# Five of the eight batches in a hardware loop, with a semaphore increment behind some waits, in a fused attention and feed-forward kernel

**Profile.** How to read it: one execution, slowest core, us unless ns; L and a number is a source line. 1 busy time by engine, 2 the same in 40 slices (tenths; PEclk the granted TensorE clock), 3 DMA queues, 4 the chain that set the end, 5 groups by cost and what they waited for, 6 DMA issues and landing times.

```text
span 411.5 us, 10277 instructions
## 1 busy us (share of the span) xinstructions
PE 386.1 (94%) x3500; PEld 347.8 (85%) x3500; DVE 290.7 (71%) x1036; ACT 284.8 (69%) x873; POOL 304.4 (74%) x417
## 2 busy tenths in 40 slices
PE   7587987989999999999999999999999999889996
PEld 7576875969899898989899888988898989768995
DVE  2857686677976789477976688477966685567654
ACT  3487696577884878477975879487966796477132
POOL 4299889478985799759976799569965898477243
PEclk9889996999999999999999999999999999989999
DMA  7572601000100110010000110011000010000000
GB/s 225 198 299 105 211 20 45 12 2 2 29 2 15 41 30 0 2 53 4 28 1 16 40 30 2 1 53 30 2 2 20 9 27 2 14 15 25 2 27 25
DMA packets 13058, 17.15 MB, mean 42 GB/s; under 512 B 2384, under 2 KB 11344, under 8 KB 12880
## 3 DMA queue, kind: packets, MB, share of 16 engines
q1 hardware_dynamic: 12432, 15.78, 11.8%
q10 hardware_dynamic: 576, 0.73, 0.5%
HBM read 14.41 MB, written 2.10 MB: 40 GB/s over the span
## 4 chain that ended last, share of the span: by engine, by line
PE 74%; POOL 11%; DVE 5%; issue 4%; ACT 2%; DMA 2%; POOLq 1%; SPq 0%; DVEq 0%
PE G_ps L1093 16%; PE G_ps L1095 14%; PE G_ps L1094 14%; PE S_ps L1190 11%; PE O_ps L1223 10%; PE T_ps L1205 8%; POOL score L476 4%; POOL score L515 3%; DMA wkv_raw<-in_wkv 2%; POOL bias L465 1%; POOL y_l L506 1%; PE G_ps L1113 1%; DVE score L927 1%; PE T_ps L1231 1%; ACT wq_h L682 1%
## 5 line engine op out<-in xcount | busy, mean ns | idle before, releaser
L644 ACT ACTIVATE score<-score,neg_max 128x129 f32<-128x129 f32 (+1 forms) x256 | 113.3, 447 | 10.8 <-DVE neg_max L927 10.1
L476 POOL TENSOR_TENSOR score<-maskrow,bias 128x386 f32<-128x386 f32 x128 | 119.0, 952 | 1.7
L927 DVE CUSTOM_DVE_ANT_0 score<-S_ps,score 128x129 f32<-128x129 f32 (+1 forms) x256 | 76.2, 353 | 40.2 <-PE S_ps L1190 40.0
L515 POOL TENSOR_SCALAR score<-score,rdenom 128x128 f32<-128x128 f32 (+1 forms) x128 | 68.2, 544 | 27.7 <-DVE rdenom L935 26.3
L653 ACT ACTIVATE score<-score,rdenom 128x128 f32<-128x128 f32 (+1 forms) x128 | 51.1, 448 | 29.0 <-DVE rdenom L935 29.0
L1205 PE MATMUL T_ps<-ident,score 128*128 128x128 f32 x384 | 54.2, 278 | 7.5 <-POOL score L515 7.4
L1205 PEld LDWEIGHTS T_ps<-ident,score 128*128 128x128 f32 x384 | 43.7, 143 | 10.1 <-issue 9.0
L1223 PE MATMUL O_ps<-pT,v_live 128*64 128x256 f32 (+1 forms) x512 | 51.3, 345 | 0.0
L644 ACT ACTIVATION_READ_ACCUMULATOR score<-score,neg_max 128x1 f32 x256 | 48.5, 190 | 0.0
L1190 PE MATMUL S_ps<-k_h,q_h 64*128 64x130 f32 (+1 forms) x256 | 43.0, 332 | 5.4 <-DVE neg_max L927 3.6
L1223 PEld LDWEIGHTS O_ps<-pT,v_live 128*64 128x64 f32 x512 | 33.0, 142 | 15.5 <-issue 5.5
(11 more groups left out here) (112 smaller groups left out, 1123.7 us busy)
## 6 DMA issues: line engine op xcount, KB each, us to landing
xs<-in_x SPq DMA_DIRECT2D x8, 256.0 KB, 2.9
scratch<-in_q SPq DMA_DIRECT2D x4, 512.0 KB, 3.3
scratch<-in_s SPq DMA_DIRECT2D x4, 512.0 KB, 5.2
scratch<-in_x SPq DMA_DIRECT2D x8, 256.0 KB, 2.7
out_rows<-out_sb SPq DMA_DIRECT2D x16, 128.0 KB, 1.7
bias<-in_bias_rows SPq DMA_DIRECT2D x1, 1544.0 KB, 7.9
scratch<-in_wo SPq DMA_DIRECT2D x2, 512.0 KB, 3.7
bias<-in_bias_rows SPq DMA_DIRECT2D x1, 772.0 KB, 9.8
```

What stands on the lines that cost most here:

```text
L476: g.tensor_tensor(score[:, h % RING, :], maskrow[:, :], bias[:, h, :], ALU.subtract).then_inc(score_bias, 1)
L515: i = g.tensor_scalar(score[:, s, c:c + w], score[:, s, c:c + w], rdenom[:, s, qt:qt + 1], 1.0, ALU.mult, ALU.mult)
L644: a.activation(score[:, s, c:c + w], score[:, s, c:c + w], ACT.Exp, bias=neg_max[:, s, qt:qt + 1], scale=-1.0, accum_out=denom[:, s, qt:qt ...
L927: v.tensor_tensor_reduce(out=score[:, s, c:c + w], in0=S_ps[i][:, s0:s0 + w], in1=score[:, s, c:c + w], scale=1.0, scalar=3.0e38, op0=ALU. ...
```

**Old kernel.**

| what | value |
|---|---|
| median of the runs | 413.3 us (411.91 to 415.3) |
| profiled execution, its own time | 413.3 us |
| its span | 411.5 us |
| instructions | 10277 |
| TensorE matmul busy | 386.1 us (94%) |
| VectorE / ScalarE / GpSimd busy | 290.7 / 284.8 / 304.4 us (71 / 69 / 74%) |
| granted TensorE clock, mean | 0.979 |

**Reference program.**

```python
xn = layernorm(x, g_in)                                   # x: 8 x 256 x 256
q = (xn @ Wq).reshape(b, n, 16, 64).transpose(0, 2, 1, 3) * 64 ** -0.5
k, v = split(xn @ Wkv)                                    # one head of 64, a null key and value in front
sim = einsum('bhid,bjd->bhij', q, k) + bias               # causal mask, and a mask per batch
attn = softmax(sim)
a = layernorm((attn @ v) @ Wo, g_out)                     # heads merged: 1024 -> 256
h = layernorm(a) * ln_gamma + ln_beta
z = silu(h @ dequant(fc1) + fc1_bias) @ dequant(fc2) + fc2_bias
out = x + (a + 0.5 * z)
```

**Patch.**

`batches` calls `batch` with Python integers for -1, 0, 1, 7, 8 and 9, and runs batches 2 to 6 as a hardware loop (`Fori`) on each engine, with `b` in a register; each threshold that depends on `b` is then computed there. `gate` adds an instruction that increments a semaphore on which nothing waits, behind the waits of six functions, in all batches.

```diff
--- before.py
+++ after.py
@@ -256,14 +256,20 @@
         tanh_done, y_ready, y_hi, y_split = (
             sem("tanh_done"), sem("y_ready"), sem("y_hi"), sem("y_split"))
 
+        dve_passed, pool_passed, pe_passed = sem("dve_passed"), sem("pool_passed"), sem("pe_passed")
 
         block = ctx.enter_context(nc.Block())
 
         def batches(eng, batch):
 
-
-            for b in range(-1, B + 2):
+            batch(-1)
+            batch(0)
+            batch(1)
+            with eng.Fori(2, B - 1) as b:
                 batch(b)
+            batch(B - 1)
+            batch(B)
+            batch(B + 1)
 
         def inside(b, lo, hi):
 
@@ -304,6 +310,12 @@
         def pair_runs(b, p):
 
             return not isinstance(b, int) or 0 <= PAIRS * b + p < PAIRS * B
+
+        def gate(eng, passed):
+
+
+            eng.sem_inc(passed, 1)
+
 
         def chunk_src(c):
             if c < 2:
@@ -446,6 +458,7 @@
                 if not isinstance(b, int) or b > 0:
 
                     pool.wait_ge(score_bias, H * b)
+                    gate(pool, pool_passed)
                 for a, w in ((1, P), (C0 + 1, N)):
                     i = g.tensor_scalar(maskrow[:, a:a + w], mask_words[:, :].bitcast(U8)[:, 0:w], -BIG, BIG, ALU.mult, ALU.add)
                 i.then_inc(mask_ready, 1)
@@ -855,6 +869,7 @@
             def aggregate(st, mv, var, t, stats, aggr, vare, n):
 
                 dve.wait_ge(stats, n)
+                gate(dve, dve_passed)
                 v.bn_aggr(mv[:, t, :], st[:, t, :]).then_inc(aggr, 1)
                 dve.wait_ge(aggr, n)
                 v.tensor_scalar(var[:, t:t + 1], mv[:, t, 1:2], EPS, None, ALU.add).then_inc(vare, 1)
@@ -1216,6 +1233,7 @@
                     pe.wait_ge(v_ready, b + 1)
                 pe.wait_ge(pT_even, 2 * n + 2)
                 pe.wait_ge(pT_odd, 2 * n + 2)
+                gate(pe, pe_passed)
                 for pair in range(2):
                     slot = 2 * ((2 * q + pair) % 4)
                     for kt in range(2):
```

**Effect.** Run time went up by 0.51%.

| | before | after |
|---|---|---|
| median of 20 runs each | 413.92 us | 415.47 us |
| lowest to highest | 410.04 to 416.37 us | 413.01 to 418.35 us |
| span of the profiled execution | 411.5 us | 411.1 us |
| its own time | 413.3 us | 412.96 us |
| instructions profiled | 10277 | 11223 |

The medians differ by 1.6 us. The ratio of the times is 1.0051, with a 95% interval of 1.0028 to 1.0075: the loop version (the kernel after) is slower by about 2.1 us (1.2 to 3.1 us). The forecast was 432 us.

The account below looks back on a forecast made before the run. The prediction took TensorE to bound the batches where the change acts. To 413.3 us it added 10 us for register work and 9 us for jumps, giving 432 us, range 417 to 456.

Parts of the forecast that it names:

- TensorE bounds the looped batches, so only what makes it wait counts: From 137 to 317 us TensorE's matmuls are busy every microsecond, other engines about 34 to 36 of each 45 us.
- register arithmetic exposes 0.06 us on TensorE at 175 places, 10 us: About 35 TensorE waits per batch: thresholds computed in registers, three or four waits per place, expose 0.06 us each, about 10 us.
- the other engines' slack absorbs their register work: On VectorE, ScalarE and GpSimd, slack of 9 to 11 us per batch absorbs most of their register work.
- each jump back costs one DMA latency of about 2.3 us, four of them 9 us: After each of the first four passes a jump probably cannot be fetched ahead; four at about 2.3 us give 9 us.
- the increments cost nothing beyond this: Semaphore increments after waits, per batch 4 on TensorE, 21 on VectorE, 9 on GpSimd, were put at nothing more.
- The way to the other side: TensorE's queue of issued matmuls covers arithmetic and refills; steady batches stay at 45 us, time 412 to 415 us.
- The heavier outcome: Thresholds on all engines lengthen the ring from scores through softmax to the transposes until it sets the period: 455 us.

**Why the prediction was wrong.**

The change cost 2.1 us (interval 1.2 to 3.1 us), where 19 us had been forecast: 10 us for register arithmetic on TensorE and 9 us for jumps. Slower was the right side, but by 0.5%, which the forecast had given a chance of only 0.10. Both terms of the sum were wrong, and what did cost was in neither.

**The main cause.** Once in each looped batch TensorE waits for the low part of the attention output, which VectorE delivers 0.41 us later than before. TensorE had been back to back, with 0.09 us of room there; the batch grew from 45.37 to 45.69 us, by 0.32 us. With the reordering that puts six transposes ahead of that wait, the loop version's batch fell back to 45.36 to 45.37 us, the same as the straight kernel with the same reordering. That shows the cause of the longer batch. It does not show all of the total, as the reordered loop version still took 2.3 us (0.6 to 4.0 us) more than the kernel before. Of the 0.32 us the semaphore increments alone, in straight code with constant thresholds, make 0.21 us; the loop with its registers adds 0.11 us through the same wait. The increments also lengthen the batch behind the loop by 0.50 us. Four looped batches from one marker to the next (1.27 us), the batch behind the loop (0.50 us) and the first one (0.15 us) make 1.92 us.

**Step: TensorE bounds the looped batches, so only what makes it wait counts.** Right. By it, a lateness elsewhere counts only where TensorE meets it with no room, and in the looped batches that was one place.

**Step: register arithmetic exposes 0.06 us on TensorE at 175 places, 10 us.** Wrong. Three or four thresholds at each of 35 places would be over 100 register instructions in a batch; TensorE's sequencer executed 34. And their time was taken as exposed, though TensorE still had matmuls queued when they ran. The trace of the loop version shows some of them on TensorE's sequencer, by line (operation, count: shortest/median/longest ns, first and last start us):

```profile
L1119 PEldq ALU_OP  x35: 32/32/36, 100.9 to 320.6; - x35
L1119 PEldq FUSED_REGOPS  x25: 37/37/51, 105.6 to 324.9; - x25
```

That is 34 x 0.035 = 1.2 us in each pass, all of it under matmuls issued earlier: the idle time of the weight loads that no wait explains was 3.6, 2.0 and 0.6 us over four batches before, and 3.4, 2.0 and 0.6 us after. In place of the 10 us the traces show nothing on TensorE.

The same step held that the other engines' slack absorbs their register work. Most of it was absorbed, but not where it stood in a chain that TensorE waits for. On ScalarE a 35 ns register instruction came between two waits ahead of a tanh, and ScalarE's idle time there was 0.27 us in the loop, against 0.19 us in straight code with the same increments. That is 0.08 of the 0.11 us that the loop adds to a batch; the other 0.03 us comes from VectorE.

**Step: each jump back costs one DMA latency of about 2.3 us, four of them 9 us.** Wrong. The jump was taken to need its instructions fetched again. Instruction fetches from 170 to 310 us, before (packets, MB, share):

```profile
q8 instruction: 11, 0.18, 0.6%
q14 instruction: 9, 0.07, 0.2%
```

The same view of the loop version has no instruction queue at all: nothing is fetched in those passes, so each engine still held its loop body when it jumped back. The jumps themselves are in the trace too (counts, then shortest/median/longest ns):

```profile
L268 PEldq COMPARE_BRANCH  x5: 76/208/243, 146.5 to 329.3; - x5
...
L268 DVEq COMPARE_BRANCH  x5: 50/56/68, 147.4 to 330.1; - x5
...
L268 ACTq COMPARE_BRANCH  x5: 40/45/54, 148.1 to 330.8; - x5
```

At 0.2 us on TensorE, under queued matmuls, and 0.05 us on the others, none moved a matmul by over 0.02 us. In the Trainium skill, the page "Runtime: NRT & Kernel Launch", section "Instruction fetch mechanics", says that a taken branch forces a DMA fetch only where its target is outside the current window of two pages. The same section gives TensorE 128 KiB, or 2048 instructions, refilled in blocks of 16 KiB. An estimate by that page, with about 930 instructions in a pass (428 matmuls, as many weight loads, the register instructions and waits), is 58 KiB. That fits in 128 KiB but not in two blocks of 16 KiB, by which TensorE would have had to fetch at each jump. The trace has no fetch, and the measurement decides. The Trainium skill's page "Advanced Engine Details and Errata", section "Control Flow Timing", puts a compare-and-branch at about 108 ns; the trace has a median of 208 ns on TensorE and of 45 to 56 ns on the others, and the measurement decides.

**Step: the increments cost nothing beyond this.** Wrong, and the most instructive miss: the increments made 0.21 of the 0.32 us in a looped batch, and the 0.50 us in the batch behind the loop. They had been put at nothing without a reason of their own. VectorE was looked at by its share of busy time, 34 of 45 us, and the 11 us left were taken as slack. But its instructions and ScalarE's ahead of the attention output wait for one another, and an increment put between a wait and the instruction behind it delays them. A shift is the pair of instructions that adds the bias to one head's scores and takes the row minimum. Where VectorE was idle, its first shift started 1.00 us behind the first scores before. Kernel before, TensorE and VectorE:

```profile
183.66 0.33 PE L1190 MATMUL S_ps<-k_h,q_h 64*128 64x130 f32 x2
```

```profile
184.66 0.29 DVE L927 CUSTOM_DVE_ANT_0 score<-S_ps,score 128x129 f32<-128x129 f32 x1 [1.12 <-PE S_ps L1190]
```

After, the same pair is 1.17 us apart:

```profile
182.27 0.33 PE L1207 MATMUL S_ps<-k_h,q_h 64*128 64x130 f32 x2
```

```profile
183.44 0.29 DVE L944 CUSTOM_DVE_ANT_0 score<-S_ps,score 128x129 f32<-128x129 f32 x1 [1.12 <-PE S_ps L1207]
```

In straight code with the increments alone the distance is 1.17 us as well (184.92 to 186.09 us), so the 0.17 us here is the increment's. With a second increment ahead of each shift the looped batch grew by another 0.10 to 0.13 us.

**The way to the other side.** It had been put at 412 to 415 us if TensorE's queue covered both arithmetic and refills. That is what happened on TensorE's own queue, all but the word refills, as there were none; it should have been the likeliest case. But the steady batches did not stay at 45.37 us, as the queue does not cover a late operand, and the measured 415.47 us lies just above. The heavier outcome, 455 us if thresholds on all engines made the ring from scores through softmax set the period, had the right place, the chain of VectorE and ScalarE, and not its size: TensorE stayed the bound and waited 0.3 us in a batch.

**Open.** The loop without increments was not tried, so the 0.11 us that it adds to them is a difference and not a run of its own, and its split between ScalarE and VectorE is read from two traces. In straight code the increments alone measured a ratio of 1.0085 (1.0045 to 1.0125), at least 1.9 us; the trace accounts for some 1.4 us at a full clock, and the rest is not explained. The reordered loop version measured 1.0055 (1.0015 to 1.0096), at least 0.6 us, where the same reading accounts for 0.2 us. So some cost in the total, seen in both, has no place found for it.

**What to carry to other kernels.**

Before pricing bookkeeping instructions on the bounding engine, ask whether that engine has queued work when they are issued. Here it ran back to back and they cost it nothing, and the cost was found on the engines that feed it, in their serial chains and not in their share of idle time. Find the one wait that is met with the least room. Here it was 0.09 us in a batch of 45 us, and moving about 0.6 us of independent work (six transposes) ahead of it took the 0.32 us out of each looped batch, though the time of the whole kernel did not measurably fall. In a loop, look for a threshold that is computed between two waits of such a chain; here that instruction cost 0.08 us in a batch. Two traces are best compared period on period at the same clock, since 1.6 us of clock hid the change in the spans.

**What the runs showed of the hardware that had not been expected.**

- A jump back in a hardware loop fetched no instructions: none in 140 us of looped code on five engines, where straight code fetched 20 packets. The branch took 56 ns on VectorE and 45 ns on ScalarE at the median, and 76 to 243 ns on TensorE.
- A register instruction for a threshold mostly took 32 to 37 ns on TensorE's sequencer, 35 ns on ScalarE's and 40 to 46 ns on VectorE's.
- One semaphore increment between a wait and the instruction behind it delayed an idle VectorE by 0.17 us (1.17 us from scores to shift in place of 1.00 us).
- A wait of TensorE that was only just met cost 0.11 us although the waiting matmul started on time: the one behind it followed by 0.22 to 0.23 us and not by 0.12 us.
